# Summing attention scores on TensorE, and the causal mask on VectorE

## The chip, the cores and the metric

The kernel runs on all 8 cores of one Trainium2 chip. Each core holds 4 of the 32 sequences, and no core talks to another. The time is the device time of the slowest core in microseconds (us), the median over repeated runs. The engines are named as in the profile: PE (TensorE), DVE (VectorE), ACT (ScalarE), POOL (GpSimd) and SP (the queue that issues every transfer).

## The reference, cut to what matters

The input is 32 sequences of 256 tokens by 128 features. Eight residual layers follow one another, each on the normalised x:

```
x = x + attn_a(norm(x))     # 16 heads of 8, 4 key heads, rope, tanh cap 50, causal softmax
x = x + ffn(norm(x)); x = x + attn_b(norm(x)); x = x + ffn(norm(x))
x = x + deltanet(norm(x)); x = x + glu(norm(x)); x = x + hawk(norm(x)); x = x + glu(norm(x))
```

The two parts that the change touches:

```
# attn_a, causal: scores above the diagonal count nothing
scores = tanh(q @ k.T / sqrt(8) / 50) * 50
probs  = softmax(where(causal, scores, -inf)); y = probs @ v
# the layer called glu above (g1 and g2 in the kernel): each token attends over its own 16 heads
att = einsum('bthd,btgd->bthg', q, k) / sqrt(8)       # 16 x 16 per token
att = softmax(att); out = einsum('bthg,btgd->bthd', att, v)
x = x + out @ Wo + bo
x = x + sum over 8 experts e of gate_e(token) * (h2 @ We[e])
```

## The kernel before, in words

Each core works on four lanes, one sequence each. A lane runs its layers in order: a (causal attention), f1, b (attention), f2, d and s (the delta rule, a recurrence over 16 chunks), r, g1, h, g2, and the store. The work of one lane on one engine is a Python generator; every `yield` ends a step. `ORDER` holds one string of digits for each engine, written out by hand or by a planner ahead of time. Digit 2 means: issue the next step of lane 2. So the string fixes in which order an engine takes the steps of the four lanes, and an engine that waits in one lane's step holds up the steps of the other lanes behind it. Between engines there are semaphores: `after("x")` is the count at which signal x has been given. `link` lets DVE or ACT wait for its own last instruction and ends a step.

Layer a. For each head PE makes a 128x384 block of scores (L449), ACT takes its tanh (L492) into a ring of 8 heads, and after each four heads one exp over 128x1536 (L499). POOL multiplies the diagonal blocks of two heads by a triangle of ones (L636, 128x512 elements, 8 of them to a lane, signal `a_masked`). PE then weighs the values and makes the denominators for four heads (L476). ACT may write a ring place again only when PE has weighed it. exp with tanh and ln with exp lie in two tables of ACT: `use_table` (L235) loads one where the last step of whichever lane used the other.

Layers g1 and g2. DVE scales q; PE makes k and v of both token tiles in PSUM (L1132). Then DVE makes, for each of the two tiles (`t` is 0 and 1, 128 tokens each), the products q[h,d]*k[g,d] as 128x2048 elements (L1104), adds over the inner 8 with a reduction from 128x2048 to 128x256 (L1231 for tile 0, L1233 for tile 1), takes the maximum over g for both tiles at once (L1235), subtracts it (L1236), and signals `shifted`. ACT takes the exp (L1188); DVE sums, inverts and scales (L1239 to L1241), makes the products with v (L1110) and adds their halves (L1249); PE adds the rest and turns the result by multiplying with the identity (L1141, K("ident")). After the output projection (L1146) come a norm, the gate and the experts: PE L1161, ACT L1204, PE L1177.

Layer s. The recurrence goes back and forth between small PE products (L897) and DVE copies (L975), 15 times to a lane.

Of the kernel before, what the change touches and what calls it, by code (L numbers as in the profile page):

```python
# [21 lines left out]
ALU = mybir.AluOpType  # L22
# [4 lines left out]
P = 128  # L27
# [19 lines left out]
RING = 8  # L47
HALVED = (0, 1)
# [35 lines left out]
def once(names):  # L84
# [6 lines left out]
    pe=("00013213102021312203012123013320000010101200000012003123000000210312101000010112112312210001011132122200"  # L91
        "12123011222132221311111332001333310210232022021100131033133233132221132123323300000300302300030000203111"
        "10231103110213012102113031001120000020310230003030101010001033101310011111221221022112112102202122120120"
        "21113230330312330123031332323323120302101322220031130002132323122232213231323331132132221333233223111132"
        "33000023320002030332300203000230200020132000223010101310302130231201212303113111311001011333131122121121"
        "11221220120123211313223200332332032202323322320232013203231212033032123331303232023030301033103103103111"
        "10010112012122212133330310210211322002022223222331133212333300331131222002330033303211021121002232133000"
        "013331111221102220123213233232223231323233233333"),
    act=("00011213210233102320011030212122330030003010100210012010210300120120120101231231221100312312012311223230"
        "10123003132001100112323331301012233312312223320030302302020330000002132301010310111130013111110010101022"  # L100
        "02102120220010203010120301103023232323231231123113113121111332231302022333221323322222332221002300322032"
        "00333330333323201111113113000100002222221022031333113330001213011100030100112000200212303210201332101211"
        "2111123133220131231313223222032012202220333333330333012220123310131231113021222223232332031333233"),
    dve=("01320102001302010021210001110010111313322222222333332333030001001000000011101011011101100000101012121111"
        "10000101020000000000202212012020221312311112111313332112233311311131232322223223333333330222222030222222"
        "02200220222000020330333033333333130313133003300111111111010100000000010100100001100220211110111111211110"
        "21011210121322222330021020000300203330320203323310330021132222122012332222213312212102022122101021331033"
        "11031303103333332300330330313122003211211321123232021122301123011232100002100223331332233333123232230312"
        "12131212013212122322030000333231333313023030101111302222222200330033312033311101002000002022312101213113"
        "1303133121110220201010210033331222322312112121311223223332323233332332222322233333333"),  # L110
    pool=("132000112233000011002201012121311232332233001313000020021001331111112223232233223333"),
    sp=("00010112212233330000111101222233332300000011111122222233333302101233"))
# [32 lines left out]
    pe_result=once(PE_ONCE),  # L145
    act_result=once(ACT_ONCE),
    dve_result=once(DVE_ONCE),
    pool_result=once(POOL_ONCE),
    dve_weighted=[("g1_weighted", TT), ("g2_weighted", TT)],
    pe_scores=[("a_scores_t", HEADS), ("b_scores", HEADS), ("b_scores_t", HEADS)],  # L150
    pe_weighed=[("a_weighed", QUADS), ("b_weighed", QUADS)],
# [1425 lines left out]
```

## Time and profile before

| what | value |
|---|---|
| time, median of 3 runs | 615.2 us (614.38 to 616.54) |
| time of the profiled execution | 612.62 us |
| span of its slowest core (core 0) | 610.8 us |
| spans of the eight cores | 601.6 to 610.8 us |
| granted TensorE clock of core 0 | 0.844 |
| busy PE, DVE, ACT, POOL | 471.5, 401.0, 335.8, 120.3 us |

The profile is of one execution on one core, and spans and busy times are read from it. Its own time is 2.6 us under the median of the runs, so a sum made on its rows is a difference, to be taken from the median. The granted clock is a share of full speed; PE runs at 2.4 or 1.2 GHz, and a mean between says how much of the time each held.

### The profile page before, as it was taken

How to read it: one execution, taken by the hardware profiler on the slowest of the kernel's cores; microseconds unless marked ns; L12 is line 12 of the kernel's file. 1: busy time of each engine (PE TensorE's matmuls, PEld its weight loads, DVE VectorE, ACT ScalarE, POOL GpSimd, SP SyncE). 2: the span in 40 equal slices, each digit the busy share in tenths (PEclk: the TensorE clock that was granted, in tenths of full speed). 3: DMA queues.
4: the chain of work that ended last, by engine and by line, in shares of the span. 5: the costliest groups of instructions: out<-in, count | busy, mean ns of one | idle time of the engine just before them, and what ended most of it. 6: DMA issues, size and time to landing. Idle time of an engine off the chain costs nothing.

```text
span 610.8 us, 15084 instructions; the slowest of 8 cores (601.6 to 610.8 us)
## 1 busy us (share of the span) xinstructions
PE 471.5 (77%) x6520; PEld 304.4 (50%) x6520; DVE 401.0 (66%) x861; ACT 335.8 (55%) x694; POOL 120.3 (20%) x96
## 2 busy tenths in 40 slices
PE   6825788777989888879756787797789786985887
PEld 3412444433634343555543576664466464663765
DVE  4790002758759977562358978639996899969940
ACT  3546999941666488412432120145687887861455
POOL 9923665420354235300000000000000000000000
PEclk9855889978989999975885677599899999696799
DMA  7357000053034110210011110000000000000001
GB/s 195 132 121 138 1 2 2 16 117 78 0 91 104 19 13 10 39 21 2 4 23 19 21 21 3 4 2 1 1 0 2 0 1 1 1 1 0 1 0 35
DMA packets 33870, 18.96 MB, mean 31 GB/s; under 512 B 19148, under 2 KB 32652, under 8 KB 32972
## 3 DMA queue, kind: packets, MB, share of 16 engines
q1 hardware_dynamic: 33804, 18.00, 13.5%
q8 instruction: 51, 0.84, 0.6%
q14 instruction: 15, 0.12, 0.1%
HBM read 11.18 MB, written 6.72 MB: 29 GB/s over the span
## 4 chain that ended last, share of the span: by engine, by line
PE 33%; DVE 33%; ACT 15%; DMA 10%; issue 6%; POOL 1%; SPq 1%; DVEq 0%; ACTq 0%; POOLq 0%
PE ps L897 5%; DVE bands L1104 4%; DVE bands L1110 4%; PE ps L476 4%; PE ps L1141 4%; DMA bands<-q_out 3%; PE ps L1161 3%; PE ps L337 2%; DVE VX L1233 2%; ACT arena L492 2%; PE ps L449 2%; DMA gram_out<-arena 2%; ACT bands L1204 2%; ACT L235 2%; DVE VX L1231 2%
## 5 line engine op out<-in xcount | busy, mean ns | idle before, releaser
L449 PE MATMUL ps<-bands 128*128 128x256 bf16 (+1 forms) x256 | 47.4, 282 | 24.6 <-ACT arena L492 10.6
L1204 ACT ACTIVATE bands<-ps,eps,small 128x128 f32<-128x128 f32 x128 | 48.0, 456 | 31.9 <-PE ps L1161 26.6
L501 ACT ACTIVATE arena<-ps,eps 128x512 f32<-128x512 f32 x64 | 42.7, 683 | 24.2 <-PE ps L449 23.7
L813 POOL TENSOR_TENSOR arena<-arena 128x512 f32<-128x512 f32 x32 | 40.7, 1286 | 75.9 <-ACT arena L501 39.6
L897 PE MATMUL ps<-arena,bands 32*32 32x16 f32 (+1 forms) x1984 | 34.3, 202 | 20.3 <-DVE arena L975 13.6
L1161 PE MATMUL ps<-w_sb,arena 128*128 128x512 f32 x64 | 41.3, 732 | 10.1 <-ACT bands L1204 10.0
L791 DVE TENSOR_REDUCE arena<-ps 128x2 f32<-128x512 f32 x64 | 41.7, 686 | 7.4 <-PE ps L744 7.0
L636 POOL TENSOR_TENSOR arena<-arena,const_sb 128x512 f32<-128x512 f32 x32 | 40.1, 1277 | 31.6 <-ACT arena L499 31.6
L897 PEld LDWEIGHTS ps<-arena,bands 32*32 32x32 f32 x1984 | 27.1, 122 | 37.6 <-issue 18.7
L449 PEld LDWEIGHTS ps<-bands 128*128 128x128 bf16 x256 | 18.0, 102 | 54.2 <-ACT arena L492 20.0
L340 PE MATMUL ps<-arena,const_sb 128*128 128x256 f32 x88 | 32.3, 452 | 13.0 <-ACT arena L349 7.0
L1141 PE MATMUL ps<-const_sb,bands 128*128 128x128 f32 x256 | 39.2, 313 | 3.6 <-DVE bands L1249 3.6
L1141 PEld LDWEIGHTS ps<-const_sb,bands 128*128 128x128 f32 x256 | 37.1, 223 | 8.5 <-DVE bands L1249 6.2
L1104 DVE TENSOR_TENSOR bands<-arena,ps 128x2048 f32<-128x2048 f32 x16 | 35.9, 2282 | 5.8 <-PE ps L1132 5.8
L476 PE MATMUL ps<-arena,VX 128*32 128x256 f32 (+1 forms) x512 | 38.4, 402 | 1.1 <-POOL arena L813 0.6
L1110 DVE TENSOR_TENSOR bands<-VX,ps 128x2048 f32<-128x2048 f32 x16 | 36.5, 2283 | 0.3
L492 ACT ACTIVATE arena<-ps 128x384 f32<-128x384 f32 x64 | 27.7, 513 | 11.4 <-PE ps L449 11.3
L744 PE MATMUL ps<-bands 128*128 128x256 bf16 x128 | 25.5, 299 | 8.6 <-DMA bands<-q_out 4.4
L514 DVE TENSOR_TENSOR arena<-ps,arena 128x256 f32<-128x256 f32 x8 | 3.4, 419 | 42.5 <-ACT arena L509 42.5
L897 PE MATMUL ps<-bands 32*32 32x32 f32 (+1 forms) x1504 | 25.4, 226 | 7.4 <-issue 3.9
L337 PE MATMUL ps<-x,const_sb 128*128 128x256 f32 x64 | 24.4, 469 | 7.1 <-DVE x L1275 3.1
L897 PEld LDWEIGHTS ps<-bands 32*32 32x32 f32 x1504 | 22.1, 129 | 12.5 <-issue 11.3
(268 smaller groups left out, 1033.3 us busy)
## 6 DMA issues: line engine op xcount, KB each, us to landing
bands<-q_out SPq DMA_DIRECT2D x8, 384.0 KB, 6.3
w_sb<-weights_dram SPq DMA_DIRECT2D x1, 2284.0 KB, 18.3
q_out<-arena SPq DMA_DIRECT2D x8, 192.0 KB, 2.7
bands<-k_out SPq DMA_DIRECT2D x4, 384.0 KB, 5.6
const_sb<-consts_dram SPq DMA_DIRECT2D x1, 1360.0 KB, 9.7
q_out<-arena SPq DMA_DIRECT2D x8, 128.0 KB, 2.3
k_out<-arena SPq DMA_DIRECT2D x4, 192.0 KB, 2.2
x<-x_dram_in SPq DMA_DIRECT2D x4, 128.0 KB, 3.5
```

The costliest lines, as they stand in the source:

```text
L449: ins = pe.matmul(ps[:, BANK, t * SEQ:(t + 1) * SEQ - lo], KX[:, hk, t * P:(t + 1) * P], QX[:, h, lo:SEQ], start=True, stop=True)
L476: ins = pe.matmul(ps[STRIP * g:STRIP * (g + 1), BANK + 1, (where - 2) * SEQ + lo:(where - 1) * SEQ], lhs, rhs, start=(i == 0 and t == 0 an ...
L501: act.activation(PR[:, n % RING, 0:width], scores, ACT.Exp, scale=scale, bias=ZERO)\
L636: e.tensor_tensor(v, v, tri, ALU.mult).then_inc(sem("a_masked"), 1)
L791: e.tensor_reduce(neg_max[:, :, n], ps[:, BANK + n % 2, :].rearrange("p (t k) -> p t k", t=TT), AX_X, ALU.max, negate=True).then_inc(sem(" ...
L813: e.tensor_tensor(PS[:, s:s + 2, :], PR[:, n:n + 2, 0:SEQ], PR[:, n:n + 2, SEQ:2 * SEQ], ALU.add)\
L897: ins = pe.matmul(out[two], lhs[two], rhs[two], skip_group_check=True, **flags)
L1104: return eng_.tensor_tensor(products[t].rearrange("p (h g d) -> p h g d", h=HEADS, g=HEADS), q_tok[:, t].unsqueeze(2).broadcast_to([P, HEA ...
L1110: return eng_.tensor_tensor(products[t].rearrange("p (g h d) -> p g h d", g=HEADS, h=HEADS), scores[:, t].rearrange("p h g -> p g h").unsq ...
L1141: ins = e.matmul(half(1)[:, t * P:(t + 1) * P], products[t][:, n * P:(n + 1) * P], K("ident"), start=(t == 0 and n == 0), stop=(n == sums ...
L1161: e.matmul(ps[:, BANK + 1, :], xn[:, t * P:(t + 1) * P], W("g_e", quad * 4 * P, (quad + 1) * 4 * P), start=True, stop=True)\
L1204: ins = e.activation(gated[:, r, n, :], ps[:, BANK + 1, n * P:(n + 1) * P], ACT.Identity, bias=ZERO, scale=small[:, 3, expert:expert + 1])
```

## The change

In layer a, DVE multiplies by the triangle, four heads at once (128x1024 elements, 4 instructions to a lane), in place of POOL with two heads at once (8 to a lane). PE waits for one mask signal for each four heads. POOL has nothing left in this layer but the clearing and the splitting of k.

In g1 and g2, the products of tile 1 are laid out as (d, h, g) and made first. PE adds the eight blocks of 128x256 by multiplying each with the identity into one PSUM block, in two steps of four. DVE makes tile 0 as before, then takes maximum and difference tile by tile; those of tile 1 read the sums of PE from PSUM. The reduction of tile 1 (L1233) is gone.

All five strings of `ORDER` are new: PE has 4 steps more to a lane, DVE 10 more, POOL 8 fewer, ACT and SP as many as before in another order. In the DVE string lane 2 now follows close behind lane 1 from the second attention on, and lane 3 comes last; the SP string lets the k parts of lane 2 go out ahead of the q parts of lane 1.

```diff
--- before.py
+++ after.py
@@ -45,6 +45,7 @@
 RING = 8
+SCORES_ON_PE = (1,)
 
@@ -88,36 +89,37 @@
 
 
 ORDER = dict(
...
 PE_ONCE = """
-    r_variance g1_n0_centered g1_n0_variance g1_latent g1_qd g1_kv g1_heads_t g1_o g1_n2_variance
+    r_variance g1_n0_centered g1_n0_variance g1_latent g1_qd g1_kv g1_summed g1_heads_t g1_o g1_n2_variance
-    g2_n0_variance g2_latent g2_qd g2_kv g2_heads_t g2_o g2_n2_variance g2_logits     g2_mixed
+    g2_n0_variance g2_latent g2_qd g2_kv g2_summed g2_heads_t g2_o g2_n2_variance g2_logits     g2_mixed
 """
@@ -146,13 +148,14 @@
+    dve_scored=[("g1_scored", len(SCORES_ON_PE)), ("g2_scored", len(SCORES_ON_PE))],
     dve_weighted=[("g1_weighted", TT), ("g2_weighted", TT)],
     act_exp=[("a_exp", HEADS // EXP_HEADS), ("b_exp", HEADS)],
-    pool_pairs=[("a_masked", HEADS // 2), ("b_summed", HEADS // 2)],
-    dve_heads=[("b_row_max", HEADS)],
+    pool_pairs=[("b_summed", HEADS // 2)],
+    dve_heads=[("a_masked", QUADS), ("b_row_max", HEADS)],
@@ -453,7 +456,10 @@
                         continue
                     yield at + 4 * m + 2.5
                     i = m - 1
-                    pe.wait_ge(*after(L + ("masked" if causal else "summed"), 2 * m))
+                    if causal:
+                        pe.wait_ge(*after(L + "masked", m))
+                    else:
+                        pe.wait_ge(*after(L + "summed", 2 * m))
                     if m == 1:
                         pe.wait_ge(*after(L + "vx"))
 
@@ -615,6 +621,13 @@
                         e.tensor_reduce(ident_16[:, :], K("ident").rearrange("p (h s) -> p s h", s=CHUNK), AX_X, ALU.add).then_inc(masks_made, 1)
                         e.wait_ge(masks_made, 4)
                         e.tensor_tensor_scan(seen_16[:, :], ones_16[:, :], ident_16[:, :], 0.0, ALU.mult, ALU.add).then_inc(masks_made, 1)
+                    tri = K("causal")[:, 0:P].unsqueeze(1).unsqueeze(1).broadcast_to([P, 4, TT, P])
+                    for quad in range(QUADS):
+                        yield 25 + 4 * quad + 4
+                        e.wait_ge(*after("a_exp", 4 * (quad + 1) // EXP_HEADS))
+                        n = 4 * quad % RING
+                        v = PR[:, n:n + 4, :].rearrange("p j (t k) -> p j t k", t=TT)[:, :, :, 0:P]
+                        e.tensor_tensor(v, v, tri, ALU.mult).then_inc(sem("a_masked"), 1)
                     yield from dve_attend(e, 25, L)
                     yield 25 + HEADS + 6.5
                     e.wait_ge(*after("a_o"))
@@ -625,15 +638,6 @@
                     e.memset(QX[32:64, :, :].rearrange("p h t -> p (h t)").bitcast(F32), 0.0).then_inc(sem("a_q_rest_cleared"), 1)
                     e.memset(bands[64:128].rearrange("p a h t -> p (a h t)").bitcast(F32), 0.0).then_inc(sem("a_rest_cleared"), 1)
                     yield from pool_split_k(e, 14, L, 32)
-                    tri = K("causal")[:, 0:P].unsqueeze(1).unsqueeze(1).broadcast_to([P, 2, TT, P])
-                    for pair in range(HEADS // 2):
-                        yield 25 + 2 * pair + 2
-                        e.wait_ge(*after("a_exp", (2 * pair + 1) // EXP_HEADS + 1))
-                        if pair == 0:
-                            e.wait_ge(consts_in, 32)
-                        n = 2 * pair % RING
-                        v = PR[:, n:n + 2, :].rearrange("p j (t k) -> p j t k", t=TT)[:, :, :, 0:P]
-                        e.tensor_tensor(v, v, tri, ALU.mult).then_inc(sem("a_masked"), 1)
                 if eng == "sp":
                     yield from sp_spread(e, 18, L, KV_A)
 
@@ -1101,6 +1105,11 @@
                 gated = wide[:, 0:TT * EXPERTS * P].rearrange("p (r e f) -> p r e f", r=2 * TT, e=EXPERTS // 2)
 
                 def score_products(eng_, t):
+                    if t in SCORES_ON_PE:
+                        return eng_.tensor_tensor(
+                            products[t].rearrange("p (d h g) -> p d h g", h=HEADS, g=HEADS),
+                            q_tok[:, t].rearrange("p h d -> p d h").unsqueeze(3).broadcast_to([P, HD, HEADS, HEADS]),
+                            k_tok[:, t].rearrange("p g d -> p d g").unsqueeze(2).broadcast_to([P, HD, HEADS, HEADS]), ALU.mult)
                     return eng_.tensor_tensor(
                         products[t].rearrange("p (h g d) -> p h g d", h=HEADS, g=HEADS),
                         q_tok[:, t].unsqueeze(2).broadcast_to([P, HEADS, HEADS, HD]),
@@ -1131,6 +1140,15 @@
                     for t in range(TT):
                         ins = e.matmul(half(2 + t), latent[:, t * P:(t + 1) * P], W("g_up", rows_=LATENT + 1), start=True, stop=True)
                     ins.then_inc(sem(L + "kv"), 1)
+                    for k, t in enumerate(SCORES_ON_PE):
+                        yield 16
+                        e.wait_ge(*after(L + "scored", k + 1))
+                        for d in range(HD):
+                            if d == 4:
+                                yield 16
+                            ins = e.matmul(half(t), K("ident"), products[t][:, d * SEQ:(d + 1) * SEQ], start=(k == 0 and d == 0), stop=(d == HD - 1),
+                                           skip_group_check=True)
+                    ins.then_inc(sem(L + "summed"), 1)
                     for t in range(TT):
                         sums = HEADS // 2 if t in HALVED else HEADS
                         for g in range(0, sums, 4):
@@ -1226,14 +1244,28 @@
                     e.wait_ge(*after(L + "q_kept"))
                     e.wait_ge(*after(L + "kv"))
                     all_heads = scores.rearrange("p t h g -> p (t h) g")
-                    score_products(e, 0)
-                    yield from link(e, "dve", score_products(e, 1))
-                    e.tensor_reduce(scores[:, 0].rearrange("p h g -> p (h g)"), products[0].rearrange("p (a b) -> p a b", b=HD), AX_X, ALU.add)
-                    yield 17
-                    yield from link(e, "dve", e.tensor_reduce(scores[:, 1].rearrange("p h g -> p (h g)"),
-                                                              products[1].rearrange("p (a b) -> p a b", b=HD), AX_X, ALU.add))
-                    yield from link(e, "dve", e.tensor_reduce(head_max, all_heads, AX_X, ALU.max))
-                    e.tensor_tensor(all_heads, all_heads, by_head(head_max, HEADS), ALU.subtract).then_inc(sem(L + "shifted"), 1)
+                    for t in SCORES_ON_PE:
+                        ins = score_products(e, t).then_inc(sem(L + "scored"), 1)
+                    on_dve = [t for t in range(TT) if t not in SCORES_ON_PE]
+                    for t in on_dve:
+                        yield from link(e, "dve", score_products(e, t))
+                        yield 17
+                        ins = e.tensor_reduce(scores[:, t].rearrange("p h g -> p (h g)"), products[t].rearrange("p (a b) -> p a b", b=HD), AX_X, ALU.add)
+                    if on_dve:
+                        yield from link(e, "dve", ins)
+                    parts = []
+                    for t in on_dve:
+                        parts.append((scores[:, t], scores[:, t], t))
+                    for t in SCORES_ON_PE:
+                        parts.append((half(t).rearrange("p (h g) -> p h g", g=HEADS), scores[:, t], t))
+                    for src, dst, t in parts:
+                        yield 18
+                        if t in SCORES_ON_PE:
+                            e.wait_ge(*after(L + "summed"))
+                        tile_max = head_max[:, t * HEADS:(t + 1) * HEADS]
+                        yield from link(e, "dve", e.tensor_reduce(tile_max, src, AX_X, ALU.max))
+                        ins = e.tensor_tensor(dst, src, tile_max.unsqueeze(2).broadcast_to([P, HEADS, HEADS]), ALU.subtract)
+                    ins.then_inc(sem(L + "shifted"), 1)
                     yield 21
                     e.wait_ge(*after(L + "exp"))
                     yield from link(e, "dve", e.tensor_reduce(head_sum, all_heads, AX_X, ALU.add))
```

## Rows read from the trace of the kernel before

**Rows 1.** The page's head and busy times of each engine.

```profile
span 610.8 us, 15084 instructions; the slowest of 8 cores (601.6 to 610.8 us)
PE 471.5 (77%) x6520; PEld 304.4 (50%) x6520; DVE 401.0 (66%) x861; ACT 335.8 (55%) x694; POOL 120.3 (20%) x96
```

**Rows 2.** Stretches: busy us of PE, PEld, DVE, ACT, POOL; PEclk; DMA share, GB/s.

```profile
60.00:120.00 60.00, 48.92 (x570) 26.23 (x568) 15.41 (x51) 57.26 (x97) 34.93 (x30) 0.94 0.01 2
322.00:410.00 88.00, 67.82 (x2140) 52.19 (x2136) 65.21 (x131) 20.83 (x49) 0.00 (x0) 0.67 0.07 12
410.00:592.00 182.00, 143.74 (x749) 103.67 (x750) 157.66 (x215) 118.89 (x258) 0.00 (x0) 0.90 0.00 1
```

**Rows 3.** The chain that ended last, whole span, shares by engine and line.

```profile
PE 33%; DVE 33%; ACT 15%; DMA 10%; issue 6%; POOL 1%; SPq 1%; DVEq 0%; ACTq 0%; POOLq 0%
PE ps L897 5%; DVE bands L1104 4%; DVE bands L1110 4%; PE ps L476 4%; PE ps L1141 4%; DMA bands<-q_out 3%; PE ps L1161 3%; PE ps L337 2%; DVE VX L1233 2%; ACT arena L492 2%; PE ps L449 2%; DMA gram_out<-arena 2%; ACT bands L1204 2%; ACT L235 2%; DVE VX L1231 2%
```

**Rows 4.** The same chain, by line, in 60:120.

```profile
by line: ACT arena L492 19.6%; issue 14.5%; PE ps L476 12.7%; ACT L235 11.1%; ACT arena L499 10.9%; POOL arena L636 6.2%; PE ps L449 3.1%; ACT arena L508 1.4%; ACT arena L353 1.4%; PE ps L724 1.2%; PE ps L662 1.2%; POOL arena L403 1.1%; PE 
```

**Rows 5.** The same chain, by line, in 322:410.

```profile
by line: PE ps L897 16.2%; PE ps L1141 13.5%; issue 8.9%; PE ps L1161 5.5%; DVE arena L949 3.6%; DMA arena<-inverse_out 3.4%; PE ps L340 3.1%; DMA small<-beta_out 3.1%; DMA inverse_out<-arena 2.9%; PE ps L337 2.9%; DVE bands L1249 2.6%; DVE
```

**Rows 6.** The same chain, by line, in 410:592.

```profile
by line: DVE bands L1104 12.3%; DVE bands L1110 11.0%; DVE VX L1231 6.1%; DVE VX L1233 6.0%; PE ps L1141 5.5%; DVE bands L1249 4.5%; PE ps L1161 4.1%; issue 3.2%; ACT bands L1204 2.9%; ACT L235 2.8%; DVE bands L1351 2.3%; DVE VX L1241 2.3%;
```

**Rows 7.** Costliest groups: shapes, count, busy us, mean ns, idle before and its releaser.

```profile
L1104 DVE TENSOR_TENSOR bands<-arena,ps 128x2048 f32<-128x2048 f32 x16 | 35.9, 2282 | 5.8 <-PE ps L1132 5.8
L1233 DVE TENSOR_REDUCE VX<-bands 128x256 f32<-128x2048 f32 x8 | 18.2, 2275 | 0.0
L1249 DVE TENSOR_TENSOR bands<-bands 128x1024 f32<-128x1024 f32 x16 | 19.5, 1218 | 0.1
L1235 DVE TENSOR_REDUCE small<-VX 128x32 f32<-128x512 f32 x8 | 5.4, 678 | 0.0
L1236 DVE TENSOR_TENSOR VX<-VX,small 128x512 f32<-128x512 f32 x8 | 5.5, 688 | 0.1
L375 DVE TENSOR_TENSOR arena<-ps,arena 128x256 f32<-128x256 f32 x20 | 8.4, 419 | 19.9 <-ACT arena L354 19.8
L636 POOL TENSOR_TENSOR arena<-arena,const_sb 128x512 f32<-128x512 f32 x32 | 40.1, 1277 | 31.6 <-ACT arena L499 31.6
L235 ACT ACT_TABLE_LOAD x19 | 24.4, 1283 | 1.9 <-PEq L1570 0.8 <-PE ps L1295 0.6 <-PE ps L449 0.3
```

**Rows 8.** Order of time on DVE: start us, duration us, line, shapes.

```profile
20.43 0.40 DVE L588 TENSOR_TENSOR arena<-arena 128x256 f32<-128x256 f32 x1
```

**Rows 9.** Order of time on PE; x counts records, two for one fp32 product.

```profile
527.44 2.08 PE L1301 MATMUL ps<-bands,w_sb 96*128 96x256 f32 x4 [1.41 <-DVE bands L1363]
...
541.47 1.03 PE L1301 MATMUL ps<-bands,w_sb 96*128 96x256 f32 x4
```

**Rows 10.** The chain in order of time: start us, us, what, 60:120.

```profile
74.48 3.73 POOL arena L636 x3
```

**Rows 11.** Waits in 322:410: who waited for whom, us, times, longest.

```profile
DVE arena L975 <- PE ps L897: 15.2, 12, 3.4
PE ps L897 <- DVE arena L975: 8.9, 10, 2.9
```

**Rows 12.** DVE busy us on L1233 alone, in two stretches.

```profile
322.00:411.00 89.00, 4.54 (x2) 0.67 0.07 12
411.00:592.00 181.00, 13.65 (x6) 0.90 0.00 1
```

**Rows 13.** A stretch with a low clock: engines in order of time.

```profile
561.35 1.50 ACT L1204 ACTIVATE bands<-ps,eps,small 128x128 f32<-128x128 f32 x4 [5.03 <-PE ps L1161]
562.90 2.08 PE L1161 MATMUL ps<-w_sb,arena 128*128 128x512 f32 x2 [1.66 <-ACT bands L1204]
```

**Rows 14.** Stretches of 20 us: busy us of each engine, PEclk.

```profile
560.00:580.00 20.00, 16.01 (x73) 11.75 (x72) 19.83 (x16) 8.73 (x23) 0.00 (x0) 0.71 0.00 1
580.00:600.00 20.00, 17.67 (x105) 12.90 (x105) 7.88 (x20) 11.35 (x31) 0.00 (x0) 1.00 0.03 7
```

More of the change, by code:

```diff
@@ L90 @@
 ORDER = dict(
[L91 to L110, printed above, removed]
@@ L111 @@
-    pool=("132000112233000011002201012121311232332233001313000020021001331111112223232233223333"),
-    sp=("00010112212233330000111101222233332300000011111122222233333302101233"))
+    pe=("01012031230021312001203131222330000010101000000120210330000001203120101210111002130000123123111022112122"
+        "12311211122111102220230233323332232232232232330021332101020031122003101233331321332332113122332003003000"
+        "00000000101111110113110310212301231021200220220000012302232021300000120120100002111200021121102120120121"
+        "12130303321231323231323132311311322302302201201213020023221303003102132023113332333213213122313333113132"
+        "23332132001021120123030300232020232000300303010101030003010301030103301032212112112303130303221210122021"
+        "21221212111212112212212012332132132112201232303032210332330133302230330033100333013001130123230310223010"
+        "23123011033203211312301121212221332211320302031312213130022020203333133331130031321310002211022323033202"
+        "0000013031131021231332212032132211221213213233313223312133333333"),
@@ new lines @@
+    act=("01001212300121200332311130202122333300000010100010120101203001201201210102313212313211212312311200220232"
+        "33232233101022300331201021200113223330110123322333121323000303030000010010010101032113122002121201212001"
+        "21212120012202002113002003030030310131023132133232213211321313311112032221211021223232223231333130033200"
+        "30300233333033301131111112222322200200100002013103110033210321323213202100102300020010201112032302013321"
+        "1031112112212312123203322122131331302022020313333333030330020313311312221021232121212333333231333"),
@@ new lines @@
+    dve=("01230121001003101002310201010012101213321223223222333333001001233121002230012002000100003112110012011221"
+        "12201222010230020001113212231121212300121210020023002003300303001010101031031131131131221121122121222113"
+        "33222333222223232323300003303333333330030000033033033330001010110011121121210101000120000020200020011020"
+        "22221221021022112111111121110103113111310101022320220022232332230320222230330230030102220321003311003231"
+        "10203023312311030330013323002313132313232310123131230210202023021102211312213122321310123102301212020310"
+        "31003013131321313222322322323102101311113102010003322232222233333333333133300130200111113233333202022200"
+        "03330000001111200001030212312012130113323321102111201022013200202113231123122322223132313121313123131322"
+        "233222333333333333333"),
@@ L114 @@
+    pool=("0321010122330012120000001300311122112211222233333333"),
+    sp=("00010212121233330000111122220123333300000011121112222233333302201133"))
 PE_ONCE = """
```

## The prediction

> **What bounds the kernel now.** I read the page's head first: PE is busy 77% of the span, DVE 66%, ACT 55%, POOL 20% [rows 1]. None is full, so no single engine's sum gives the time, and the chain that ended last says what does: PE and DVE a third each, ACT 15%, DMA 10% [rows 3]. Then I cut the span where the changed steps lie [rows 2]. From 60 to 120 us, layer a, ACT is busy 57.3 of 60 us, DVE only 15.4. From 322 to 410 the recurrence of the later lanes runs together with g1 of the first two; PE has 67.8 of 88 us at a granted clock of 0.67, DVE 65.2. From 410 to 592 g and h fill everything: DVE is busy 157.7 of 182 us, PE 143.7. The chain inside each stretch agrees. In 60:120 it is ACT's tanh, exp and table loads, and POOL's mask with 6.2% [rows 4]. In 322:410 the five PE lines shown (L897, L1141, L1161, L340, L337) have 41.2% [rows 5]. In 410:592 the four long DVE lines have 35.4%, of which L1233, the reduction that goes, 6.0% [rows 6].
>
> **Layer a, the mask.** POOL loses 32 masks of 1.277 us, 40.1 in all; DVE gets 16 of 128x1024 elements. L1249 is the same operation and size out of SBUF: 1.218 us [rows 7], so 19.5 us more on DVE. They fall on an engine that idles 44.6 of 60 us [rows 2]; without that cover they would cost up to 19.5. On the path stood three masks in a row, 3.73 us [rows 10]; for four heads one mask of 1.22 now stands where two stood. I take 3.73 - 1.22 = 2.5 us of gain. The bounds are 0 (a DVE mask comes late by as much) and 2.5 (that piece is all that L636 has on the chain: 6.2% of 60 is 3.7). The steps have no DMA. Queues: a mask that waits for its exp now holds DVE's queue. The new DVE string puts the last mask of lane 0 ahead of the second of lane 1 and the first of lane 2, though ACT makes the exp of lane 2 two exps earlier, and the last masks of lane 3 stand inside the router steps of lanes 0 to 2 and the rope steps of b. Who waits for those is PE's weighing (L476) and the next norms. On POOL, the splitting of k for b (lane 1) no longer stands behind the masks of lane 3. I cost this order at nothing, since DVE's idle share covers it, and keep it as a bound below.
>
> **Layer a, the tables.** Walking the strings of ACT over the steps of the lanes gives 19 changes of table in the old one, as many as the trace has, and 17 in the new one; the two that go are in layer a. Each is 1.283 us [rows 7], ACT is the engine that sets this stretch, and L235 is 11.1% of its chain [rows 4]: 2.6 us gained, at least 0. What comes late next there is tanh and exp themselves, so nothing further follows from faster masks.
>
> **g1 and g2, DVE.** For each of 8 (two layers, four lanes) the reduction of 2.275 us goes [rows 7]. Maximum and difference are cut in two: a 128x512 costs 0.678 and 0.688, a 128x256 out of PSUM 0.419, so 2 x 0.419 - 0.678 = 0.16 and 2 x 0.419 - 0.688 = 0.15 are added. Net 2.275 - 0.31 = 1.965, in all 15.7 us. The products of tile 1 in their new layout read k with a stride of 16 elements innermost; L1104 and L1110, whose patterns differ from each other, cost the same (2.28), so I take 2.28; were such a read half as slow again, 8 x 1.1 = 9 us of the gain would go. On the path: the page gives L1233 2% of 610.8, that is 12.2 us or 5.4 of 8 [rows 3]; 10.9 of its 13.65 us after 411 are on the chain [rows 6, 12]. Gain 5.4 x 1.965 = 10.6 us; bounds 0 and 15.7.
>
> A 128x256 on DVE took 0.419 us with an operand in PSUM and 0.40 with both in SBUF [rows 7, 8], 0.02 apart. The Trainium skill (VectorE: DVE Perf Modes, the section on the TRN2 errata) has 120 cycles of fixed cost out of PSUM against 58 out of SBUF, 0.065 us apart. By that the two reads of PE's sums in each of 8 would cost 16 x 0.065 = 1.0 us over SBUF, by the rows 0.3, and the sum below would be 0.7 us worse.
>
> **g1 and g2, PE.** Eight products of 128x256 with the identity for each of 8. Two such calls at the end of h took 1.03 us at the faster clock and 2.08 at the slower [rows 9], so eight take at most 4.1 or 8.3 us; 33 to 66 us of new PE work. Its cover: once tile 1's products are signalled, DVE still makes tile 0's products (2.28), their reduction (2.28), maximum and difference (0.42 each), 5.4 us. At full clock 4.1 is hidden; at half clock DVE would wait 2.9. From 410 to 592 the clock is 0.90, half speed for a fifth of the time: six sets x 0.2 x 2.9 = 3.5 at most. As DVE mostly holds steps of other lanes to fill such a gap, I take 1.0. From 322 to 410 two sets fall [rows 12], and PE itself is the chain for 41%. At 0.67 two thirds of the time is at half speed, a set costs 4.1/3 + 8.3 x 2/3 = 6.9, and 2 x 6.9 x 0.41 = 5.7 us lie on the path, because PE takes them in order with the recurrence: there DVE's copies (L975) waited 15.2 us for PE and PE's L897 8.9 us for them [rows 11]. Bounds 0 and 13.8. PE now also waits for the first products of the lane (2.28) with the steps of other lanes queued behind it.
>
> **Sum.** -2.5 - 2.6 - 10.6 + 1.0 + 5.7 = -9.0 us. It stands against the profiled execution's own 612.62 (span 610.8 and 1.8 around it), which gives 603.6; that execution was 2.6 under the median, and from 615.2 I forecast 606.2, rounded 606.
>
> **The rivals.** (1) Slower: PE becomes the bound in g. If DVE's read of tile 1's sums waits for the whole set each time, because PE's queue reaches it only then, the 5.4 reductions on the chain are replaced by 5.4 x 4.1 = 22.1 us against 15.7 of gain (10.6 + 5.1): +6.4, 622. It decides from 15.7/5.4 = 2.9 of the 4.1 us exposed. For it: PE is busy 79% in 410:592 already. Against: the 5.4 us of cover, and that PE stood idle 38 us there.
> (2) No change: the freed DVE time turns into idle. DVE already idles 24.3 us in 410:592 while lanes wait for PE and ACT; then only layer a's 5.1 us come, against 6.7 on PE: 617.
> (3) The clock. In 560:580 the granted clock was 0.71 [rows 14], after ACT waited 5.03 us for a PE that had had little to do, and the same L1161 took 2.08 us [rows 13]; in 580:600 PE was busy 17.7 of 20 at 1.00. If the sums kept PE at 2.4 GHz: in 322:410 two thirds of 88 us are at half speed, 41% of them PE's chain, 24 us, of which at most half returns; L897 is mostly short calls, so say 6. In 410:592 a fifth of 182 with 15% PE chain returns 2.7. With both 606 - 8.7 = 597. The Trainium skill (TensorE: Matmul & The Clock Gate, "Why this matters for your kernels") advises keeping TensorE busy without pause for the full clock; it speaks for this rival, and the two stretches agree with it.
> (4) The strings alone. They reorder all layers. If they took half of DVE's 24.3 idle us in 410:592 we would be at 594; if they added as much, at 618. I have no row that prefers a sign.
>
> **Chances and range.** The forecast 0.46 (its own range 599 to 613), rival 1 0.17, rival 2 0.12, rival 3 0.12, rival 4 on the fast side 0.13. From 592 to 620 leaves out half of rival 1 and the ends of 3 and 4, under 0.2. Below 0.3%, that is 1.8 us, a measurement of this kernel can't tell a difference (its three runs span 2.2 us). Faster by more: 0.46 + 0.12 + 0.13 = 0.71. Within: most of rival 2, 0.10. Slower: rival 1 and the rest of 2, 0.19.
>
> **What would show it.** L1233 gone, DVE busy near 401 + 19.5 - 15.7 = 405 us; POOL busy near 80; 17 table loads; 128 new PE records of 128x256 on the identity; 16 masks near 1.22 us on DVE; in the waits, DVE's maximum of tile 1 waiting for PE under 10 us in all. If these waits are over 20 us, rival 1 has it; if DVE's busy share in the g stretch falls with the time unchanged, rival 2; if the clock there rises over 0.95, rival 3. I am wrong too if the products of tile 1 take much over 2.28 us, or if layer a ends later than before, its masks being late on DVE.

## The result, and the profile after

The changed kernel took 607.3 us (median of 10 runs, 604.4 to 611.2), the kernel before 614.0 beside it: a ratio of 0.990, 95% interval 0.987 to 0.993, or 6.4 us less. The ratio is one of means, without one execution in which one die of the chip ran longer and at a lower clock than the other; the two medians are 6.7 us apart. I had forecast 9.0 us less. In another group of runs the same kernel came out at 0.990 again (0.986 to 0.994).

The page of the changed kernel: head, busy times, and the chain that ended last by engine and by line.

```profile
span 604.9 us, 15340 instructions; the slowest of 8 cores (598.2 to 604.9 us)
...
PE 482.1 (80%) x6648; PEld 319.1 (53%) x6648; DVE 395.7 (65%) x885; ACT 331.4 (55%) x692; POOL 81.1 (13%) x64
...
PE 38%; DVE 25%; ACT 18%; DMA 10%; issue 7%; SPq 2%; POOL 0%; DVEq 0%; ACTq 0%
PE ps L482 5%; PE ps L1149 4%; PE ps L901 4%; PE ps L1179 4%; DVE bands L1119 3%; DMA bands<-q_out 3%; ACT arena L498 3%; PE ps L452 3%; ACT L238 3%; ACT bands L1222 2%; PE ps L343 2%; DMA arena<-inverse_out 2%; PE ps L340 2%; PE ps L748 2%; ACT arena L507 2%
```

Against [rows 1] POOL lost 39 us and DVE only 5, since the masks came to it. PE gained 11 us, though its new sums alone are 39.7: the rest of its work took 29 us less, and the granted clock of the core was 0.876, against 0.844 before. The chain changed more than the time: DVE fell from 33% of it [rows 3] to 25%, PE rose from 33 to 38, and the new sums, L1149, are 4% of it themselves.

Its groups, as in [rows 7]: the new sums, the masks, and the table loads.

```profile
L1149 PE MATMUL ps<-bands,const_sb 128*128 128x256 f32 x128 | 39.7, 469 | 1.6 <-DVE bands L1109 1.6
L630 DVE TENSOR_TENSOR arena<-arena,const_sb 128x1024 f32<-128x1024 f32 x16 | 19.3, 1224 | 39.4 <-ACT arena L505 39.4
L238 ACT ACT_TABLE_LOAD x17 | 21.8, 1283 | 2.8 <-PE ps L343 1.0 <-PE ps L452 0.9 <-PEq L1602 0.8
```

From the views by line of the same kernel (lowest, median and highest ns, first and last start): the products of tile 1 in the new layout, those of tile 0, and the maximum out of SBUF and out of PSUM.

```profile
L1109 DVE TENSOR_TENSOR bands<-arena,ps x8: 2280/2286/2289, 336.8 to 560.3; 128x2048 f32<-128x2048 f32 x8
L1113 DVE TENSOR_TENSOR bands<-arena,ps x8: 2280/2280/2281, 339.0 to 562.5; 128x2048 f32<-128x2048 f32 x8
L1266 DVE TENSOR_REDUCE small<-VX x8: 398/410/420, 349.9 to 568.7; 128x16 f32<-128x256 f32 x8
L1266 DVE TENSOR_REDUCE small<-ps x8: 414/421/425, 351.5 to 570.0; 128x16 f32<-128x256 f32 x8
```

Each part on DVE lasts about what was taken for it: masks 1.224 us, products 2.286 against 2.280, reads of PE's sums 0.421 against 0.410 out of SBUF. By the Trainium skill (VectorE: DVE Perf Modes, the section on the TRN2 errata) the last two would be 0.065 us apart, an estimate from the 120 and 58 cycles of its table. The trace does not agree: it has 0.011.

Who waited at the two ends of the new hand-over, in the view of L1149: first PE for the products, then DVE for the sums (us, times). Such a view counts PE's matmuls and its weight loads apart, so that one wait can stand in it twice: the 3.6 us are one set of sums, 2.0 us in the loads and 1.6 in the matmuls.

```profile
  DVE bands L1109: 3.6, 2
...
  DVE small L1266: 0.4, 1
```

DVE waited for one of the eight sets of sums, 0.4 us. Yet the sums are on the chain. The stretches of [rows 2], with the same columns:

```profile
60.00:120.00 60.00, 47.71 (x574) 27.20 (x575) 24.97 (x59) 56.46 (x97) 0.00 (x0) 0.97 0.01 2
322.00:410.00 88.00, 68.86 (x2151) 52.48 (x2140) 59.14 (x126) 17.49 (x40) 0.00 (x0) 0.79 0.05 10
410.00:592.00 182.00, 161.26 (x1019) 123.23 (x1018) 146.03 (x231) 125.00 (x278) 0.00 (x0) 0.96 0.01 2
```

The chain by line, in 322:410 and then in 410:592:

```profile
by line: PE ps L901 15.2%; PE ps L1149 11.5%; issue 10.7%; DVE VX L1253 4.8%; DMA arena<-inverse_out 4.5%; DMA inverse_out<-arena 2.6%; DVE bands L1109 2.6%; PE ps L1128 2.6%; PE ps L1141 2.5%; DVE arena L979 2.5%; DVE bands L1119 2.5%; DVE
...
by line: DVE bands L1119 10.0%; PE ps L1179 8.7%; PE ps L1149 8.4%; ACT bands L1222 4.0%; PE ps L1195 3.8%; DVE bands L1109 3.8%; ACT L238 3.5%; PE ps L1159 3.4%; issue 3.4%; DVE bands L1281 3.3%; PE ps L1317 3.3%; PE ps L343 2.7%; PE ps L1
```

L1149 has 11.5% of 88 and 8.4% of 182 us, 10.1 + 15.3 = 25.4 us of the chain. DVE's wait of 0.4 us can't explain this. I read it so: other work on PE is queued behind the sums, as PE takes its steps in order. Three of its pieces on the chain in order of time (start us, us; eight records are half a set):

```profile
342.26 3.71 PE ps L1149 x8
...
446.92 1.83 PE ps L1149 x8
...
486.69 3.68 PE ps L1149 x8
```

A set thus holds PE for 3.7 us at 2.4 GHz (1.83 for half a set) and 7.4 at 1.2, a little under the 4.1 and 8.3 taken. Against them, the granted clock rose from 0.67 to 0.79 in 322:410 and from 0.90 to 0.96 in 410:592 [rows 2], more of the time at 2.4 GHz and less at 1.2.

Where the lanes stand, from the views by line: the DVE instruction that ends layer a, the one that ends the recurrence, and the one that ends the attention of g. The last two numbers ahead of the shapes are the start of the first and of the last. Of the kernel before:

```profile
L621 DVE TENSOR_TENSOR x<-x,ps x4: 420/422/423, 84.6 to 150.7; 128x256 f32<-128x256 f32 x4
L1093 DVE TENSOR_TENSOR x<-x,arena x4: 424/424/426, 304.8 to 419.0; 128x256 f32<-128x256 f32 x4
L1253 DVE SCALAR_TENSOR_TENSOR x<-ps,col_sb,x x8: 472/483/484, 379.0 to 589.2; 128x256 f32<-128x256 f32 x8
```

And of the changed one:

```profile
L634 DVE TENSOR_TENSOR x<-x,ps x4: 400/416/422, 92.9 to 133.3; 128x256 f32<-128x256 f32 x4
L1097 DVE TENSOR_TENSOR x<-x,arena x4: 424/425/427, 312.5 to 432.4; 128x256 f32<-128x256 f32 x4
L1285 DVE SCALAR_TENSOR_TENSOR x<-ps,col_sb,x x8: 474/475/484, 389.4 to 585.4; 128x256 f32<-128x256 f32 x8
```

The last lane leaves layer a 17.4 us earlier, but the recurrence 13.4 us later. From there to the last L1285 it takes 153.0 us against 170.2. So what this lane gains in layer a is lost before the end of the recurrence, and what is left is made behind it, in g and h.

### The profile page after: what moved, and what is told of

Same layout as the page of the kernel before. It is cut to its first block, busy times and chain, and to the rows that moved or that the text cites. A ratio compares the mean times of both kernels' runs of the same rounds, so it can differ in the third digit from the quotient of the medians.

```text
span 604.9 us, 15340 instructions; the slowest of 8 cores (598.2 to 604.9 us)
## 1 busy us (share of the span) xinstructions
PE 482.1 (80%) x6648; PEld 319.1 (53%) x6648; DVE 395.7 (65%) x885; ACT 331.4 (55%) x692; POOL 81.1 (13%) x64
## 4 chain that ended last, share of the span: by engine, by line
PE 38%; DVE 25%; ACT 18%; DMA 10%; issue 7%; SPq 2%; POOL 0%; DVEq 0%; ACTq 0%
PE ps L482 5%; PE ps L1149 4%; PE ps L901 4%; PE ps L1179 4%; DVE bands L1119 3%; DMA bands<-q_out 3%; ACT arena L498 3%; PE ps L452 3%; ACT L238 3%; ACT bands L1222 2%; PE ps L343 2%; DMA arena<-inverse_out 2%; PE ps L340 2%; PE ps L748 2%; ACT arena L507 2%
## 5 line engine op out<-in xcount | busy, mean ns | idle before, releaser
L630 DVE TENSOR_TENSOR arena<-arena,const_sb 128x1024 f32<-128x1024 f32 x16 | 19.3, 1224 | 39.4 <-ACT arena L505 39.4
L1179 PE MATMUL ps<-w_sb,arena 128*128 128x512 f32 x64 | 35.0, 640 | 9.1 <-ACT bands L1222 4.7
L1149 PE MATMUL ps<-bands,const_sb 128*128 128x256 f32 x128 | 39.7, 469 | 1.6 <-DVE bands L1109 1.6
L482 PE MATMUL ps<-arena,VX 128*32 128x256 f32 (+1 forms) x512 | 36.2, 381 | 0.2 <-DVE arena L630 0.2
L1149 PEld LDWEIGHTS ps<-bands,const_sb 128*128 128x128 f32 x128 | 30.1, 240 | 9.5 <-DVE bands L1109 2.0
L748 PE MATMUL ps<-bands 128*128 128x256 bf16 x128 | 28.2, 330 | 7.6 <-DVE arena L795 4.2
L1159 PEld LDWEIGHTS ps<-const_sb,bands 128*128 128x128 f32 x256 | 32.4, 196 | 3.3 <-issue 1.9
L1159 PE MATMUL ps<-const_sb,bands 128*128 128x128 f32 x256 | 34.0, 282 | 0.2
L901 PE MATMUL ps<-bands 32*32 32x32 f32 (+1 forms) x1504 | 25.4, 219 | 9.1 <-issue 8.9
```

Source lines behind the costliest of these rows:

```text
L482: ins = pe.matmul(ps[STRIP * g:STRIP * (g + 1), BANK + 1, (where - 2) * SEQ + lo:(where - 1) * SEQ], lhs, rhs, start=(i == 0 and t == 0 an ...
L901: ins = pe.matmul(out[two], lhs[two], rhs[two], skip_group_check=True, **flags)
L1149: ins = e.matmul(half(t), K("ident"), products[t][:, d * SEQ:(d + 1) * SEQ], start=(k == 0 and d == 0), stop=(d == HD - 1), skip_group_che ...
L1159: ins = e.matmul(half(1)[:, t * P:(t + 1) * P], products[t][:, n * P:(n + 1) * P], K("ident"), start=(t == 0 and n == 0), stop=(n == sums ...
L1179: e.matmul(ps[:, BANK + 1, :], xn[:, t * P:(t + 1) * P], W("g_e", quad * 4 * P, (quad + 1) * 4 * P), start=True, stop=True)\
```

## Experiments

Each ratio is to the kernel before, run beside it; 0.01 of it is 6.1 us. The runs were made in three groups, and ratios of different groups are compared through the kernel before, whose median was 613.0 to 614.6 us in all of them. "New strings" are the order tables of the changed kernel, "old strings" those of before.

**Taking the parts back in the new strings.** The reduction of tile 1 returns to DVE behind that of tile 0, in one step with it; PE's two steps stay in the string, empty. Maximum and difference stay cut in two. The first kernel does this alone:

```
-                    for k, t in enumerate(SCORES_ON_PE):
...
+                    yield 16
+                    yield 16
...
-                        ins = score_products(e, t).then_inc(sem(L + "scored"), 1)
+                        score_products(e, t)
...
+                        ins = e.tensor_reduce(scores[:, 1].rearrange("p h g -> p (h g)"), products[1].rearrange("p (a b) -> p a b", b=HD), AX_X, ALU.add)
```

> The changed kernel with the reduction of tile 1 back on DVE and no summing on PE; masks stay on DVE, strings stay. Theory 1: the g part's net gain (10.6 minus 6.7 us, 0.6%) is lost, 0.992 to 0.996; if PE's cost was overrated and DVE's relief is worth all of 10.6 us, up to 1.007. Theory 2: still 0.990. Theory 3 (PE's new work keeps the clock up): granted clock falls back from 0.88 to about 0.85 and the ratio goes to 1.00 or over.

Measured: 1.031 (1.026 to 1.036), 633.8 us. The second gives only the masks back to GpSimd, two heads each, their steps put into POOL's string in the order of the exps:

```
-    pool_pairs=[("b_summed", HEADS // 2)],
-    dve_heads=[("a_masked", QUADS), ("b_row_max", HEADS)],
+    pool_pairs=[("a_masked", HEADS // 2), ("b_summed", HEADS // 2)],
+    dve_heads=[("b_row_max", HEADS)],
```

> The changed kernel with the masks back on POOL, two heads each; sums stay on PE. Theory 1: 2.5 us (0.4%) lost, 0.994. Theory 2: 0.990. Against both: if layer a's mask is late on POOL in this order, the last lane leaves layer a some 10 us later and the ratio is over 1.

Measured: 0.997 (0.993 to 1.000), 612.5 us. The third does both, so that only the strings are new:

> The new strings with the old work: masks on POOL (two heads each, their places in POOL's string after the exps of the new ACT string), the reduction of tile 1 on DVE again, PE's two summing steps and DVE's four mask steps empty; maximum and difference stay cut by tile. Theory 1 (the terms of the forecast: DVE's reduction and the masks carry the gain): only the two table loads come, ratio to the kernel before near 0.996, or over 1 if the strings fit only the new work. Theory 2 (the strings carry the gain): 0.990, as the changed kernel.

Measured: 1.042 (1.037 to 1.047), 640.1 us. The changed kernel ran in the same group:

> The changed kernel again, on the chip of the three variants: 0.987 to 0.992 by every theory. It is the common measure for the other three.

Measured: 0.990 (0.986 to 0.994), 608.4 us. So in the new strings the sums on PE are worth 1.031 - 0.990 = 0.041, 25 us (give or take 4), and the masks on DVE 0.997 - 0.990 = 0.007, 4 us (give or take 3). The strings without the work cost 26 us. In that kernel more is new than the strings: maximum and difference are cut by tile (some 2.5 us more on DVE by the prediction's rows), the two reductions stand in one step, and GpSimd's masks are where I put them. Stretch 410:592 of the kernel with its sums on DVE:

```profile
410.00:592.00 182.00, 140.69 (x928) 102.71 (x928) 151.45 (x228) 111.61 (x242) 0.00 (x0) 0.84 0.00 1
```

The same of the one with its masks on GpSimd:

```profile
410.00:592.00 182.00, 161.83 (x1095) 122.56 (x1093) 153.19 (x244) 122.46 (x271) 0.00 (x0) 0.96 0.01 2
```

Without PE's sums the granted clock is 0.84 in that stretch, with them 0.96. The mean of the eight cores there is 0.86 without and 0.98 with them. In the first of these two the last lane leaves the recurrence at 448.8 us instead of 432.4 and takes 165 us from there to its last step of g instead of 153. What the masks on GpSimd do is in the view of their line, first for the kernel that gives them back, then for the kernel before: PE's weight loads waited for them 6.9 us and 1.5 us.

```profile
L644 POOL TENSOR_TENSOR arena<-arena,const_sb x32: 1262/1276/1315, 52.0 to 132.2; 128x512 f32<-128x512 f32 x32
...
  PEld ps L482: 6.9, 4
...
L636 POOL TENSOR_TENSOR arena<-arena,const_sb x32: 1251/1270/1465, 50.2 to 131.6; 128x512 f32<-128x512 f32 x32
...
  PEld ps L476: 1.5, 3
```

**Each part alone in the old strings.** Here steps had to be put into the strings of before by hand: the masks each behind its last exp, PE's sums where the trace of before has the products done. These are one placement of many. The sums alone (the products of tile 1 are made first here):

```
+                    for k, t in enumerate(SCORES_ON_PE):
+                        yield 16
+                        e.wait_ge(*after(L + "scored", k + 1))
...
-                    score_products(e, 0)
-                    yield from link(e, "dve", score_products(e, 1))
+                    score_products(e, 1).then_inc(sem(L + "scored"), 1)
+                    yield from link(e, "dve", score_products(e, 0))
```

> The kernel before with tile 1's products first and its sums on PE, in the old strings; PE's two summing steps of each lane are put into the old PE string where the trace of before has PE at the time the products end (3 to 9 steps after k and v). Theory 1 (the relief of DVE itself is worth what leaving it out cost, 25 us): far under 0.99, 0.96 to 0.97. Theory 2 (most of those 25 us were misfit: strings made for one set of work run badly with another): 0.98 to 1.01, so the relief alone is small. My forecast's terms: 615.2 - 10.6 + 6.7, 0.994.

Measured: 1.022 (1.019 to 1.026), 627.2 us. The masks alone, on DVE for four heads at once:

> The kernel before with the masks on DVE, four heads each, put into the old DVE string where the exps end in the trace of before. The forecast's term: 2.5 us, 0.996. From the other side, the mask on POOL in the new strings cost 4.1 us, so 0.993. If DVE's queue holds up other lanes: over 1.

Measured: 1.003 (1.001 to 1.005), 614.6 us. Both:

> Both changes of work in the old strings. If the two terms add: product of the two ratios above. If the strings carry nothing of their own: 0.990 as the changed kernel. If new strings are needed to cash in the relief: about 1.00.

Measured: 1.027 (1.024 to 1.031), 629.7 us. In the old strings, with the places that I gave the steps, neither part gains. The chain by engine of the kernel with the sums alone:

```profile
PE 48%; ACT 19%; DVE 18%; DMA 7%; issue 6%; SPq 1%; POOL 1%; ACTq 0%; DVEq 0%; POOLq 0%
```

And from the view of its sums, how long PE sat idle ahead of them for DVE's products (us, times; loads and matmuls are counted apart):

```profile
  DVE bands L1107: 7.1, 6
```

DVE was relieved: its share of the chain fell from 33% to 18%. PE took it all, from 33 to 48. Its weight loads waited 5.3 us for the products at four of the eight sets; the other 1.9 us are matmuls in the same waits. Would a later place in PE's string save this? The steps of the sums were moved back in PE's string, by about 2.4 us as I reckoned it, and nothing else was changed. In the traces six of the eight sets start 1.1 to 2.6 us later behind the start of the products of tile 1, and two as before. The first of the four lines of the string that differ:

```
-        "33000023320002030332300203000230200020132000223010101310302130231201212303113111311001011333100311221211"
+        "33000023320002030332300203000230200020132000223010101310302130231201212303113111311001011333103101221211"
```

> The kernel before with the sums of tile 1 on PE in the old strings, the two summing steps 2.4 us later in PE's string than in the first try (1.022), where PE stood 7.1 us at its head waiting for DVE's products. If PE's wait at the head of its queue made the loss: 1.010 or less. If not the place but the PE work and the string of DVE made it: 1.018 to 1.03.

Measured: 1.008 (1.006 to 1.011), 620.0 us. Six tenths of the loss came from the place. In the view of its sums there is no wait of PE for products, and one line for who waited for them:

```profile
  DVE small L1255: 2.3, 2
```

The kernel is some 9 us faster than with the earlier place, and still slower than before. The granted clock in 410:592 is 0.91 and 0.92 in these two, against 0.90 in [rows 2], and the mean of all cores over the whole run about 0.855 and 0.865, against 0.849. So in the old strings the sums raise the clock too, but less than in the new ones (0.833 to 0.883 over the whole run).

**What PE's sums cost, and what DVE's reduction costs.** In the new strings PE makes its sums as after the change, but DVE also reduces tile 1 and uses its own result:

```
+                        ins = e.tensor_reduce(scores[:, 1].rearrange("p h g -> p (h g)"), products[1].rearrange("p (d a) -> p a d", d=HD), AX_X, ALU.add)
...
+                        parts.append((scores[:, t], scores[:, t], t))
```

> The changed kernel in which DVE also reduces tile 1 again (reading the new layout with a stride of 256 elements) and takes maximum and difference from its own sums; PE's 8 products stay and are waited for, their result is not used. Against the variant with the sum on DVE and none on PE (1.031): theory 3, PE's extra work pays by holding the clock: under 1.02. Theory 1, PE's work costs 0 to 6.7 us: 1.031 to 1.042. If it costs its whole 33 us: 1.08.

Measured: 1.042 (1.039 to 1.045), 638.8 us. The added reduction reads with 256 elements between those that it adds, and this is dearer than I had reckoned:

```profile
L1254 DVE TENSOR_REDUCE VX<-bands 128x256 f32<-128x2048 f32 x8 | 29.1, 3632 | 0.0
```

So DVE has 29.1 us more than after the change, and the kernel 0.052, 32 us (give or take 3): DVE's time in g costs about 1.1 us for each. Against the kernel with its sums on DVE alone, this one adds PE's eight sets (33.6 us of PE) and 29.1 - 18.2 = 10.9 us of DVE, for 0.011, 7 us (give or take 4). At 1.1 the DVE part is 12, and PE's sets come to 7 - 12 = -5 us: no cost that can be seen. The granted clock of the two, mean of all cores, was about 0.865 with the sets and 0.833 without. That DVE's price is linear from 18 to 29 us is an assumption here. Without it the two runs give only a bound: if DVE's added 10.9 us did not help, the sets cost at most the 7 us, 11 with the error. And this holds for a kernel in which DVE does more than after the change. The chain of the one with both sums, by line in 322:410 and then in 410:592:

```profile
by line: PE ps L901 17.1%; issue 12.8%; DVE VX L1254 12.2%; PE ps L1149 7.7%; DVE VX L1253 5.5%; PE ps L343 5.1%; PE ps L1159 4.8%; PE ps L1141 3.6%; PE ps L340 3.0%; DVE arena L979 2.8%; PE ps L1128 2.6%; DVE bands L1119 2.5%; PE ps L1132 
...
by line: DVE bands L1119 10.8%; DVE VX L1254 9.9%; DVE VX L1253 6.1%; DVE bands L1113 6.1%; DVE bands L1109 5.1%; issue 4.8%; DVE bands L1282 3.9%; PE ps L1318 3.3%; PE ps L1179 3.2%; PE ps L1141 3.0%; PE ps L1328 3.0%; ACT L238 2.8%; DVE b
```

The sums have 6.8 us of the chain here (7.7% of 88) where they have 25.4 in the changed kernel. What they cost in the changed kernel itself was not measured.

**More on PE.** First, each set of sums made twice, the first thrown away:

```
+                            e.matmul(half(t), K("ident"), products[t][:, d * SEQ:(d + 1) * SEQ], start=(d == 0), stop=(d == HD - 1),
+                                     skip_group_check=True)
+                        for d in range(HD):
```

> The changed kernel with PE making the 8 products of tile 1 twice, the first time for nothing, in the first of its two summing steps. If PE's sums are hidden and the clock gives back what they take: 0.990 to 1.000. The forecast's price, 6.7 us for 8 sets, once more: 1.001. If a set lies on the path in full, 8 x 4.1 = 33 us: 1.044. The clock theory expects the granted clock to rise from 0.88 towards 0.91.

Measured: 1.027 (1.024 to 1.031), 632.2 us. Eight more sets (31.7 us of PE) cost 0.038, 23 us, or 2.9 us each, and the clock of the cores no longer rose: 0.88 to 0.89, as after the change. Part of this price is a wait: the view of the second eight calls has DVE's maximum of tile 1 waiting for them.

```profile
  DVE small L1269: 7.4, 2
```

Then tile 0's products summed on PE too, so that DVE has no reduction. Its first maximum waits until both tiles are summed, so it has no cover either behind the products of tile 0:

```
-SCORES_ON_PE = (1,)
+SCORES_ON_PE = (1, 0)
```

> The changed kernel with the sums of both tiles on PE: DVE loses a second reduction of 2.28 us in each of 8, PE gets 8 more products each, 128x256; all strings kept (one summing step of PE is one tile), DVE's reduction step empty. DVE may read the bank only when both tiles are summed, so DVE has no work of the lane left to cover PE's. If relief of DVE is what pays (32 us in 5.2% between the variants with both sums and the changed kernel): 0.96 to 0.98. If PE is now the engine that sets g (161 of 182 us busy): 1.00 to 1.04, with waits of DVE's maximum for PE over 20 us.

Measured: 1.044 (1.040 to 1.047), 642.4 us. Its group of sums:

```profile
L1147 PE MATMUL ps<-bands,const_sb 128*128 128x256 f32 x256 | 62.8, 403 | 1.6 <-DVE bands L1109 1.6
```

Who waited for them:

```profile
  DVE small L1255: 40.5, 8
```

DVE is 18 us lighter than after the change and waits 40.5 us in eight waits, 5.1 each; 33 us are lost. This is the first rival's wait, and it comes when the cover is gone.

**Two table loads.** In layer a two loads of the table already in place are added, in two lanes:

```
+                        if n == 8 and lane in (1, 2):
+                            act.preload_act_table_set("exp_and_others")
```

> The changed kernel with two table loads more on ACT in layer a (the same table once more, before the ninth tanh of lanes 1 and 2). The forecast's term says each is on the path: 2 x 1.28 = 2.6 us, 0.994. If layer a is not what decides the end, 0.990.

Measured: 0.996 (0.993 to 0.999), 611.8 us: 0.006 over the changed kernel, 4 us (give or take 3).

```profile
L499 ACT ACT_TABLE_LOAD  x2: 1283/1283/1283, 73.9 to 88.1; - x2
```

The view of the added line has both loads in layer a, 2.6 us in all. What they cost agrees with what they last, within a wide error.

## Why the number came out near, point by point

The time came out 1 us from the forecast's, in its own range and on the forecast's side; against the kernel beside it the gain was 6.4 us where I had said 9.0. That it came so near is in good part luck, since three large terms nearly cancel. Of the mechanism this much is borne out: in the new strings DVE was an engine to relieve in g, and PE's sums arrive under DVE's cover (0.4 us of waits where I had said under 10). POOL's 81.1 us, 17 loads, the 128 records of the sums and masks of 1.224 us came as written. DVE, for which I had said 405, had 395.7, as other work of it took less: the instruction that is L385 before and L388 after has a median of 598 ns before and 415 after. What shortened it was not tested. The sizes are another matter. The terms of the two engines in g were both too unfavourable, by some 6 and, if DVE's price is linear, by some 12 us; the strings, put at nothing, cost 26.

- **Layer a, mask (-2.5).** In the new strings 4 us (give or take 3), in the old ones +2. The sign and size hold in the new strings only. There the wait of PE's weight loads for GpSimd's masks was 6.9 us, against 1.5 in the kernel before; that the new order of ACT's exps leaves them less room is my reading, not tested. My working also set three old masks, of six heads, against one new one, of four; one and a half would match, and the term would be 0.6 us smaller.
- **Layer a, tables (-2.6).** Two added loads cost 4 us (give or take 3), which agrees; the two that went were not put back by themselves. The 17.4 us that the last lane gains over the whole of layer a are not seen behind it, as it leaves the recurrence 13.4 us later.
- **DVE's relief (-10.6).** Mis-sized. I multiplied 1.965 us by the share of L1233 that is on the chain, 5.4 of 8. The run with both reductions gives 1.1 us of time for each us of DVE's work in g, so the net relief of 15.7 us would be some 17. A reduction that is not on the chain by the profile can still delay what DVE does for other lanes behind it: with DVE's second reduction added and PE's sums kept, the last lane leaves the recurrence at 445.8 us instead of 432.4. DVE is not alone in this, for with PE's sums doubled it is 444.4.
- **PE's sums (+5.7 and +1.0).** Mis-sized. I priced 410:592 by DVE's waits, which are 0.4 us; but the sums hold 25.4 us of the chain, by PE's queue. What they cost in time where DVE reduces both tiles is nonetheless not seen (-5, give or take 4, by the assumption of a linear price; 11 at most without it). The clock was higher with them, and a higher clock is what could pay for them: this is the third rival's mechanism, in the stretches that it named, and its mark (over 0.95 in g) was reached with 0.96. I had given it 0.12 as a case by itself; by the mark that I had set, it has its part in the result beside the forecast. How many microseconds the clock gave back was not measured by itself. In the old strings the mark was not reached (0.91 and 0.92).
- **New layout of the products (0).** Held: 2.286 against 2.280 us.
- **The strings (0).** This is the step that failed most. With the old work the new strings cost 26 us, outside my bounds for them (594 to 618), and with the new work in the old strings, as I placed it, the kernel is 5 to 14 us slower than before with the sums alone, 17 with both. Work and order could not be priced by themselves here: the gain of 25 us for the sums was seen only in the new strings, and in the old ones the two places tried both lost. My sum took the order at nothing and the work at its bare price, and came out near by luck, because what I left out on both sides nearly cancels: along one path of the runs, 26 for the strings (with their two loads fewer), -7 for the masks (1.042 to 1.031) and -25 for the sums make -6, where I had -2.6, -2.5 and -3.9.
- **Rival 1.** Its wait is real (5.1 us a set with both tiles on PE) but needs the cover gone, as I argued. The place where PE did come nearest to the bound is the old strings, with 48% of the chain, through queued work of other lanes, which I had not listed.
- **Rival 2.** Of 410:592 DVE idles 36.0 us after, 24.3 before. Part of the freed time did turn idle, but the last lane goes from the recurrence to its last step of g 17 us faster.

What stays open: which of the changed places in the new strings makes them 26 us dear without the work, and whether another order of the old strings would bring the sums a gain. The first would need the strings of each engine changed by themselves, and this wasn't tried.

## What to carry to other kernels

In a kernel whose queues are ordered by hand, a share of the chain prices an instruction for that order only: price moved work with its place, and try it at two places before judging it (1.1 to 2.6 us later on PE was worth some 9 us here). Look for a cost not only in waits for the new result but in what is queued behind the new work. And new work on an engine that stands idle between bursts, with a clock that falls there, can cost less than it lasts: in the new strings eight sets, 33.6 us of PE, cost 11 us at most where DVE reduced both tiles, while eight more on top of the changed kernel cost 23.

## What the runs showed of the hardware

- A DVE reduction of 128x2048 to 128x256 took 2.28 us with its elements side by side and 3.63 with a step of 1,024 bytes from one to the next. This fits the Trainium skill (SBUF — State Buffer, the section on the DMA port swizzle), which has a penalty for each read that crosses to a new line of 16 bytes. The products of tile 1 are another operation, which reads k out of PSUM with a step of 16 elements, and showed none: 2.286 us against 2.280.
- More work on PE raised its granted clock in the new strings, in 410:592 from 0.84 to 0.96 on the slowest core; doubling the sums brought 0.98. In the old strings the same sums moved it from 0.90 to 0.91 or 0.92 only. Why the order decides this stays open.
